# Attention keys and values made in the opening of phase one and kept in memory; two low halves of weights on GpSimd

## What was changed

The keys and values are made right behind the first transposes of phase one, by 8 and 16 fp32 matmuls in the `joint` banks, biased, stored to memory and read back in phase two (8 transfers for the keys at o = 12, 12 for the values at o = 13). Their weights and the context are loaded ahead of `wv`, `wr` and `wrc`. The v product of the first tile goes to `joint` and not to `ring`. The low halves of `wr` and `wrc` are made on GpSimd. ScalarE and VectorE get a new order in the opening. What phase two did for keys and values is gone, and the halves of `vd_raw` are made somewhat earlier there.

```diff
--- before.py
+++ after.py
...
 
         def sb(name, shape, dt=F32):
-            return ctx.enter_context(nc.sbuf_tensor("a_" + name, shape, dt))
+            tensor = ctx.enter_context(nc.sbuf_tensor("a_" + name, shape, dt))
+            at["a_" + name] = nc.sbuf_base - 4 * math.prod(shape[1:])
...
 
+        xwv = over("xwv", "a_wt_hi", [P, M, C])
+        xwk = nc.alloc_sbuf_tensor_at("a_xwk", [P, M, C], F32, offset=at["a_wt_hi"] + 4 * M * C)
+        context = over("context", "a_sm", [P, M, B * KEYS])
+        bv = over("bv", "a_dl", [P, C])
+        keys_out = over("keys_out", "a_aa", [P, M, B * KEYS])
+        values_out = over("values_out", "w2", [KEYS, B, C])
+
         def col(name, m):
             i = COLS.index(name) * M + m
...
             sp.dma_start(cols[:], io["cols"]).then_inc(consts_in.sem, 16)
             for i, name in enumerate(("wk", "wv", "wr", "wrc")):
                 sp.dma_start(RAW[i], io[name].rearrange("(m p) n -> p m n", p=P)).then_inc(raw_in[i].sem, 16)
+                if i == 0:
+                    sp.dma_start(context[:], io["ctx"].rearrange("(m p) k -> p m k", p=P)
+                                 ).then_inc(context_in.sem, 16)
+                    sp.dma_start(xwv[:], io["xwv"].rearrange("(m p) n -> p m n", p=P)).then_inc(xwv_in.sem, 16)
+                    sp.dma_start(bv[:], io["bv"].to_broadcast([P, C])).then_inc(context_in.sem, 16)
+                    sp.dma_start(xwk[:], io["xwk"].rearrange("(m p) n -> p m n", p=P)).then_inc(xwk_in.sem, 16)
 
             def early(i):
                 sp.dma_start(EARLY_RAW[i], io["wkc"][:, i * C:(i + 1) * C].rearrange("(m p) n -> p m n", p=P)
...
                             last.then_inc(joint_ready.sem, 1)
                     last.then_inc(wt_used.sem, 1)
 
...
+                            last = split_product(nc, to[n][:], st, mvg, kb == 0, kb == M - 1)
                         if hf == 1 and n < 3:
                             last.then_inc(ready.sem, 1)
...
+
+            def keys_and_values():
+
+                pe.wait_ge(context_in.sem, 32)
+                pe.wait_ge(xwv_in.sem, 16)
+                for b in range(B):
+                    for m in range(M):
+                        last = nc.tensor.matmul(joint[b][0:KEYS, :], context[:, m, b * KEYS:(b + 1) * KEYS],
+                                                xwv[:, m], start=m == 0, stop=m == M - 1)
+                    last.then_inc(values_ready.sem, 1)
+                pe.wait_ge(xwk_in.sem, 16)
+                for g in range(M):
+                    for m in range(M):
+                        last = nc.tensor.matmul(joint[2 + g % 2][:, g // 2 * B * KEYS:(g // 2 + 1) * B * KEYS],
+                                                xwk[:, m, g * P:(g + 1) * P], context[:, m],
+                                                start=m == 0, stop=m == M - 1)
+                    last.then_inc(keys_ready.sem, 1)
...
 
             for s in (used["rc"], wt_used, h2_ready):
                 s.give_places(pe)
             pe.wait_ge(consts_in.sem, 32)
             xn_ready[0].item(pe, 0, 0, 1)
             transposes(xn, xt_ready, lambda n: None)
+            keys_and_values()
             pe.wait_ge(w_lo_ready.sem, 1)
             mixed(0, 0, "k", WK, False, lambda n: xt_taken.item(pe, 0, 0, n), k_ready)
             pe.wait_ge(w_lo_ready.sem, 2)
-            mixed(0, 0, "v", WV, False, lambda n: k_taken.item(pe, 0, 0, n), v_ready)
-            pe.wait_ge(w_lo_ready.sem, 3)
-            mixed(0, 0, "r", WR, True, lambda n: v_taken.item(pe, 0, 0, n), r_ready)
-            pe.wait_ge(w_lo_ready.sem, 4)
+            pe.wait_ge(values_taken.sem, B)
+            pe.wait_ge(keys_taken.sem, M)
+            mixed(0, 0, "v", WV, False, lambda n: None, v_ready, joint)
+            pe.wait_ge(w_lo_aside.sem, 1)
+            mixed(0, 0, "r", WR, True, lambda n: k_taken.item(pe, 0, 0, n), r_ready)
+            pe.wait_ge(w_lo_aside.sem, 2)
+            v_taken.item(pe, 0, 0, M)
 
             def period(q, b, nxt):
...
                 else:
                     used[name].item(act, q, b, 2)
 
-            def take(q, b, name, ready, taken, to, free=lambda m: None):
+            def take(q, b, name, ready, taken, to, source=ring, free=lambda m: None):
                 for m in range(M):
                     free(m)
                     product_done(q, b, name, ready, m)
-                    nc.scalar.copy(to[:, m], ring[m][:]).then_inc(taken.sem, 1)
+                    nc.scalar.copy(to[:, m], source[m][:]).then_inc(taken.sem, 1)
 
             def take_r(q, b):
                 for t in range(T):
...
 
+            def keys():
+                act.wait_ge(keys_ready.sem, M)
+                for g in range(M):
+                    nc.scalar.activation(keys_out[:, g], joint[2 + g % 2][:, g // 2 * B * KEYS:(g // 2 + 1) * B * KEYS],
+                                         ACT.Identity, bias=col("bk", g)).then_inc(keys_taken.sem, 1)
+
+            def store_keys_and_values():
+                act.wait_ge(keys_taken.sem, M)
+                act.dma_start(scratch["k"], keys_out[:]).then_inc(keys_stored.sem, 16)
+                act.wait_ge(values_taken.sem, B)
+                act.dma_start(scratch["v"].rearrange("b k c -> k b c"), values_out[:]).then_inc(values_stored.sem, 16)
+
             def next_front():
 
...
             weight_high(0)
-            weight_high(1)
             to_h(0, 0, xt_ready, xt_taken, 0, "ln1_g", "ln1_b")
             pre(0, 0, "k", 0, lambda hf: None)
             pre(0, 0, "k", 1, lambda hf: None)
+            high(0, 0, "k", 0, lambda hf: None)
             pre(0, 0, "v", 0, lambda hf: None)
-            high(0, 0, "k", 0, lambda hf: None)
-            act.wait_ge(w_lo_ready.sem, 2)
-            weight_high(2)
             high(0, 0, "k", 1, lambda hf: None)
+            weight_high(1)
             pre(0, 0, "v", 1, lambda hf: None)
-            wt_high(0, 0, 0, 1)
             high(0, 0, "v", 0, lambda hf: used["k"].item(act, 0, 0, hf + 1))
             pre(0, 0, "r", 0, lambda hf: used["k"].item(act, 0, 0, hf + 1))
+            keys()
+            high(0, 0, "v", 1, lambda hf: used["k"].item(act, 0, 0, hf + 1))
+            act.wait_ge(w_lo_ready.sem, 2)
+            take(0, 0, "k", k_ready, k_taken, k[:, 0], ring)
+            weight_high(2)
+            pre(0, 0, "r", 1, lambda hf: used["k"].item(act, 0, 0, hf + 1))
+            store_keys_and_values()
+            high(0, 0, "r", 0, lambda hf: used["v"].item(act, 0, 0, hf + 1))
+            exp_under_max(0, 0, 0)
+            act.wait_ge(values_ready.sem, B)
+            wt_high(0, 0, 0, 1)
+            weight_high(3)
+            high(0, 0, "r", 1, lambda hf: used["v"].item(act, 0, 0, hf + 1))
+            log_of_sum(0, 0, 0)
+            act.wait_ge(w_lo_aside.sem, 1)
+            take(0, 0, "v", v_ready, v_taken, v, joint)
             wt_high(0, 0, 1, 1)
-            take(0, 0, "k", k_ready, k_taken, k[:, 0])
-            weight_high(3)
-            high(0, 0, "v", 1, lambda hf: used["k"].item(act, 0, 0, hf + 1))
+            exp_of_steps(0, 0, 0)
             wt_high(0, 0, 2, 1)
-            exp_under_max(0, 0, 0)
-            pre(0, 0, "r", 1, lambda hf: used["k"].item(act, 0, 0, hf + 1))
-            act.wait_ge(w_lo_ready.sem, 4)
-            high(0, 0, "r", 0, lambda hf: used["v"].item(act, 0, 0, hf + 1))
-            log_of_sum(0, 0, 0)
-            high(0, 0, "r", 1, lambda hf: used["v"].item(act, 0, 0, hf + 1))
-            take(0, 0, "v", v_ready, v_taken, v)
-            exp_of_steps(0, 0, 0)
+            share_of_first(0, 0, 0)
             wt_high(0, 0, 3, 1)
-            share_of_first(0, 0, 0)
+            act.wait_ge(w_lo_aside.sem, 2)
             take_r(0, 0)
+            act.wait_ge(values_stored.sem, 16)
 
             def period(q, b, nxt):
                 to_h(q, nxt, xt_ready, xt_taken, 0, "ln1_g", "ln1_b")
...
 
+            def weight_low(i):
+                pool.wait_ge(raw_in[i].sem, 16)
+                pool.wait_ge(w_hi_ready.sem, i + 1)
+                nc.gpsimd.tensor_tensor(w_lo[:, i], RAW[i], w_hi[:, i].bitcast(F32), ALU.subtract
+                                        ).then_inc(w_lo_aside.sem, 1)
+
             root(0, 0, 0)
+            weight_low(2)
+            weight_low(3)
             periods(pool, period, closing)
 
         @block.vector
...
 
+            def value_bias(b):
+                if b == 0:
+                    dve.wait_ge(context_in.sem, 32)
+                dve.wait_ge(values_ready.sem, b + 1)
+                nc.vector.tensor_tensor(values_out[:, b], joint[b][0:KEYS, :], bv[0:KEYS, :], ALU.add
+                                        ).then_inc(values_taken.sem, 1)
+
             def remaining_ratios():
...
             weight_low(0)
-            weight_low(1)
             mix(0, 0, "k", 0)
             low(0, 0, "k", 0)
             mix(0, 0, "k", 1)
+            low(0, 0, "k", 1)
             mix(0, 0, "v", 0)
-            low(0, 0, "k", 1)
```

(154 more changed lines are left out.)

## The program it belongs to

```python
def _L0_xattn_ref(query, key, value, Wq, bq, Wk, bk, Wv, bv, Wo, bo):   # key = value = ctx_1024, 2 x 77 x 512
    q = _split_heads(query @ Wq.T + bq)
    k = _split_heads(key @ Wk.T + bk)
    v = _split_heads(value @ Wv.T + bv)
    scores = jnp.einsum('bhnd,bhmd->bhnm', q, k)
    attn = jax.nn.softmax(scores, axis=-1)
    out = jnp.einsum('bhnm,bhmd->bhnd', attn, v)
    ...
    return out @ Wo.T + bo
...
h = layer_norm(x, ln1_g, ln1_b)
k = time_shift(h, mix_k) @ Wk_t.T
v = time_shift(h, mix_v) @ Wv_t.T
r = jax.nn.sigmoid(time_shift(h, mix_r) @ Wr_t.T)
wkv_out, new_state = wkv(w, time_first, k, v)
```

## Where the time went without the edit

| | |
|---|---|
| median of 3 runs | 2029.68 us (2025.72 to 2030.25) |
| the profiled execution | 2028.9 us, span 2026.8 us |
| busy: PE, DVE, ACT, POOL | 96%, 75%, 58%, 9% of the span |
| PE, DVE busy in 40 to 50 us | 8.12, 9.93 of 10 us |
| PE, DVE busy in 100 to 110 us | 10.00, 10.00 of 10 us |
| PE, DVE busy in 1475 to 1485 us | 10.00, 4.54 of 10 us |
| GpSimd subtraction or sum of 128x2048 f32 | 4.6 us |

### Its profile

How to read it: one execution, slowest core, us unless ns; L and a number is a source line. 1 busy time by engine, 2 the same in 40 slices (tenths; PEclk the granted TensorE clock), 3 DMA queues, 4 the chain that set the end, 5 groups by cost and what they waited for, 6 DMA issues and landing times.

```text
span 2026.8 us, 25310 instructions
## 1 busy us (share of the span) xinstructions
PE 1942.6 (96%) x9056; PEld 1604.9 (79%) x9056; DVE 1514.0 (75%) x2326; ACT 1172.0 (58%) x2568; POOL 183.4 (9%) x105
## 2 busy tenths in 40 slices
PE   5999999999999998999999999999997999999988
PEld 4788888888888877888888888888786887788876
DVE  7999999999898986655555655555457777787787
ACT  6777777777878766323223222232256777766772
POOL 0000000000000000010110101011012111110131
PEclk9999999999999999999999999999998999999999
DMA  4143434353524366514224052331630111110121
GB/s 168 61 165 127 168 124 171 100 192 99 198 104 166 125 216 236 182 57 131 97 91 167 25 184 71 118 134 54 227 95 14 55 68 68 68 51 27 59 68 47
DMA packets 116098, 231.99 MB, mean 114 GB/s; under 512 B 12379, under 2 KB 13147, under 8 KB 112901
## 3 DMA queue, kind: packets, MB, share of 16 engines
q1 hardware_dynamic: 101365, 196.80, 28.8%
q10 hardware_dynamic: 14608, 33.58, 4.3%
HBM read 179.68 MB, written 50.66 MB: 114 GB/s over the span
## 4 chain that ended last, share of the span: by engine, by line
PE 48%; issue 6%; ACT 3%; DVE 3%; POOL 1%; SPq 0%; DMA 0%; POOLq 0%; ACTq 0%; DVEq 0%
PE b_wide L87 7%; PE b_wide L89 7%; PE b_wide L88 7%; PE b_pair L89 6%; PE b_pair L87 6%; PE b_pair L88 6%; ACT c_pr L1804 2%; PE b_spare L87 2%; PE b_spare L89 2%; PE b_spare L88 2%; PE b_bias_sum L88 1%; PE b_bias_sum L89 1%; PE b_bias_sum L87 1%; PE b_wide L1525 1%; SPq L1275 0%
## 5 line engine op out<-in xcount | busy, mean ns | idle before, releaser
L1932 ACT ACTIVATE b_relu<-b_wide 128x512 f32<-128x512 f32 x128 | 76.6, 599 | 481.1 <-PE b_wide L89 481.1
L2366 DVE TENSOR_TENSOR b_sq<-b_relu 128x512 f32<-128x512 f32 x128 | 89.7, 700 | 211.6 <-ACT b_relu L1932 211.6
L87 PE MATMUL a_joint<-a_wt_hi 128*128 128x512 f32 x512 | 203.6, 398 | 9.8 <-DVE a_wt_lo L805 9.8
L87 PE MATMUL b_wide<-in_hi,w_hi 128*128 128x512 f32 x512 | 200.9, 392 | 3.5 <-DVE b_ones L2327 3.5
L89 PE MATMUL a_joint<-a_wt_hi,a_wt_lo 128*128 128x512 f32 x512 | 201.1, 393 | 0.0
L88 PE MATMUL a_joint<-a_wt_lo,a_wt_hi 128*128 128x512 f32 x512 | 201.0, 393 | 0.0
L89 PE MATMUL b_wide<-in_hi,w_lo 128*128 128x512 f32 x512 | 199.9, 390 | 0.0
L88 PE MATMUL b_wide<-in_lo,w_hi 128*128 128x512 f32 x512 | 199.9, 390 | 0.0
L87 PE MATMUL b_pair<-b_wv_hi,sq_hi 128*128 128x512 f32 x512 | 199.3, 389 | 0.0
L89 PE MATMUL b_pair<-b_wv_hi,b_sq_lo 128*128 128x512 f32 x512 | 199.2, 389 | 0.0
L88 PE MATMUL b_pair<-b_wv_lo,sq_hi 128*128 128x512 f32 x512 | 199.2, 389 | 0.0
(11 more groups left out here) (324 smaller groups left out, 4808.0 us busy)
## 6 DMA issues: line engine op xcount, KB each, us to landing
a_wt<-w_dram SPq DMA_DIRECT2D x128, 512.0 KB, 3.6
w<-w_dram SPq DMA_DIRECT2D x128, 256.0 KB, 2.8
a_x<-x_dram SPq DMA_DIRECT2D x8, 1024.0 KB, 5.4
h_scratch<-a_h ACTq DMA_DIRECT2D x8, 1024.0 KB, 4.5
x_scratch<-a_x ACTq DMA_DIRECT2D x8, 1024.0 KB, 6.2
wc_scratch<-a_k ACTq DMA_DIRECT2D x32, 256.0 KB, 4.7
rc_scratch<-a_going ACTq DMA_DIRECT2D x32, 256.0 KB, 2.0
x<-x_scratch SPq DMA_DIRECT2D x32, 256.0 KB, 6.1
```

What stands on the lines that cost most here:

```text
L87: nc.tensor.matmul(out, s_hi, m_hi, start=start, stop=False)
L1932: nc.scalar.activation(relu[:, o % 2], wide[o % 2][:], ACT.Relu).then_inc(relu_done.sem, 1)
L2366: nc.vector.tensor_tensor(sq[:, o % 2], relu[:, o % 2], relu[:, o % 2], ALU.mult).then_inc(sq_done.sem, 1)
```

## A guess before measuring

The prediction took TensorE to bound both the opening and phase two's last tile: 12.8 us removed, less 3 us for the stall, less 3 us in the opening, about 7 us faster, 2022.8 us, range 2016 to 2029.5 us.

## Timing with the edit

Run time stayed within half a per cent, up by 0.28%.

The changed kernel takes 2034.87 us (median of 8 runs, 2031.73 to 2036.98), the kernel before 2029.55 us in the same comparison (8 runs, 2025.72 to 2030.25). The ratio is 1.0028, with a 95% interval of 1.002 to 1.0037: 5.3 us slower, beyond the measurement's uncertainty.

The account below looks back on a forecast made before the run.

Parts of the forecast that it names:

- 3 us were forecast: Opening: the first joint low half, and TensorE with it, comes later by about the k product's delay, plus 3 us.
- The matmuls and a wait leave phase two: 12.8 us.: Phase two's last tile: 7.2 us value matmuls, 4.5 us key matmuls and a 1.5 us wait go, about 0.4 us overlapping.
- The transfers ahead of the w2 loads stall TensorE: 2 to 6 us, 3 us in the sum.: Phase two's last tile: SyncE's 8 more transfers delay the w2 load; TensorE stalls 2 to 6 us, plus 3 us.
- k starts 3.5 us later since 11 us of matmuls don't fit a gap of 7 us, and TensorE loses 3 us by it.: Opening: 11 us of matmuls exceed a 7.05 us gap; k starts about 3.5 us later, near 28 us; plus 3 us.
- The first joint low half comes later by the new order and the later k product together, up to 8 us in the worst case.: Opening: low half, before at 62.2 us, slips about as much as k; 8 us if ScalarE's and VectorE's new order delays it.
- The worst case: Both places: new order delays first joint low half by 8 us, SyncE's transfers stall TensorE for 6 us, giving 2031 us.
- GpSimd's 4.6 us for a low half just fits, and VectorE is relieved of two subtractions.: Opening: GpSimd's 4.6 us low half fits; VectorE loses two 2.3 us subtractions, gains two short bias sums, waits for casts.

## Review

### Why the prediction was wrong

The forecast was 7 us faster (2022.8 us, with 2029.5 us as the upper bound). The kernel came out 5.3 us slower, at 2034.87 us.

**The main cause of the outcome: the opening loses 10.6 us where 3 us were forecast, and the largest part of that comes from the two low halves on GpSimd.** While GpSimd made them, VectorE stood still. A tensor_scalar of 0.7 us took 4.98 us and a copy of two columns took 4.45 us, both ending with GpSimd's instruction: 8.6 us of VectorE's time for two subtractions that it does itself in 2.3 us each. VectorE was the engine that TensorE waited for there (6.80 us ahead of the first joint matmul), so moving work off it this way made it slower. With both subtractions back on VectorE and nothing else changed, the first low half of the joint weights came 4.2 us earlier, and the kernel took 2029.27 us, level with the one before (ratio 1.0002, 0.9993 to 1.0011). With the subtractions left out altogether the first joint low half came 6.0 us earlier, and the kernel took 2030.96 us.

This is what the Trainium skill, page SBUF — State Buffer, section Who interferes with whom, says of the port pair that the two engines share: a VectorE instruction in a two-port mode, which copy and tensor_scalar can enter, contends with GpSimd, and whoever issues first has the pair for its whole instruction while the other is blocked. The trace agrees: the tensor_scalar took 4.98 us instead of 0.7 us, to the end of GpSimd's instruction. The section also says that a VectorE instruction with two SBUF inputs contends with a GpSimd instruction that reads SBUF, and the product of two inputs shown below agrees, with 1.77 us instead of 0.69 us.

VectorE's two timelines give the rest of the 10.6 us. The first low half of v starts at the same time in both kernels, at 35.17 us in the changed one and here in the kernel before:

```profile
35.21 1.22 DVE L720 TENSOR_TENSOR a_mixf_lo<-a_mixf,a_mix_hi 128x1024 fp32r<-128x1024 f32 x1
```

Between it and the first joint low half the changed kernel has the two stops (8.6 us), two groups of mixing that VectorE had already done by then in the kernel before (2.7 us), the two bias sums of the values (1.2 us) and a wait of 0.4 us, and one subtraction less (2.2 us), which comes to the 10.6 us but for rounding. The mixing came late because VectorE, in its new order, stood 4.88 us for a cast that waited for the later k product. Whether another order would have saved it was not tested.

The medians alone don't rank the causes. With the 8 key transfers issued by ScalarE alone the kernel took 2030.09 us, and with 6 of the 24 key and value matmuls alone 2029.17 us: each of these also brings it level with the kernel before.

Point by point:

- *The matmuls and a wait leave phase two: 12.8 us.* Right within 0.3 us. With the stall nearly gone (the key transfers issued by ScalarE) phase two was 10.8 us shorter than before, with 1.08 us of stall and 0.6 us of a new wait for ScalarE's bias row left in it: 12.5 us.
- *The transfers ahead of the w2 loads stall TensorE: 2 to 6 us, 3 us in the sum.* The mechanism was right and the term too small. The stall was 4.41 us, and what it drew after it was left out of the sum: TensorE's granted clock was 0.64 and 0.93 in the next two stretches of 4 us, an estimated 1.7 us more (4 x 0.36 + 4 x 0.07), and the bias row's 0.6 us. That is 6.7 us; phase two lost 8.5 us (12.8 less the 4.3 us by which it got shorter). Of the 1.8 us between, 0.7 us is a longer wait at the start of phase two (4.2 us against 3.5 us), and the rest has no cause put to it. The 8 key transfers were most of the loss: issued by ScalarE, the stall was 1.08 us and phase two 6.5 us shorter than in the changed kernel.
- *k starts 3.5 us later since 11 us of matmuls don't fit a gap of 7 us, and TensorE loses 3 us by it.* Right in kind, and the size near: k started 4.0 us later, at 28.25 us, but the v product behind it only 2.5 us later (39.28 us against 36.74 us), as the k product had begun at the lower clock in the kernel before (0.50 in 22 to 26 us) and ran at 1.00 now. With 6 of the 24 matmuls the first joint low half came 3.6 us earlier.
- *The first joint low half comes later by the new order and the later k product together, up to 8 us in the worst case.* The worst case named a delay of VectorE and was too small: 10.6 us. It looked for it in the order of the work, which has a part of about 2.7 us, and not in GpSimd.
- *GpSimd's 4.6 us for a low half just fits, and VectorE is relieved of two subtractions.* This is the step that failed. It asked only whether GpSimd would be ready in time for TensorE (it was: the first was done at 50.0 us, ahead of the r product at 53.79 us), and put the cost for VectorE at nothing. It was 8.6 us of standing still. The profile before had the sign of the opposite. In VectorE's and GpSimd's timelines of the kernel before:

```profile
1490.40 2.30 DVE L2321 TENSOR_TENSOR c_wq_lo<-c_wq_raw,c_wq_hi 128x1024 fp32r<-128x1024 f32 x1
1492.63 1.77 DVE L2366 TENSOR_TENSOR b_sq<-b_relu 128x512 f32<-128x512 f32 x1
1494.44 0.69 DVE L2384 TENSOR_TENSOR b_sq_lo<-b_sq,sq_hi 128x512 fp32r<-128x512 f32 x1
...
1489.97 1.66 POOL L2109 TENSOR_TENSOR b_acc<-b_acc,b_b 1x512 f32<-1x512 f32 x1 [14.73 <-DVE b_acc L2380]
1492.36 1.50 POOL L2112 TENSOR_TENSOR c_acc_lo<-b_acc,c_acc_hi 128x512 fp32r<-128x512 f32 x1 [0.73 <-ACT c_acc_hi L1929]
```

  A product of 0.69 us took 1.77 us and ended 0.5 us behind GpSimd's instruction (1492.36 + 1.50 = 1493.86 us).

With both the subtractions and three quarters of the matmuls out, the first joint low half stood at 61.73 us, against 62.21 us in the kernel before. These two are large enough for the whole loss, but that run also spared VectorE 4.6 us of subtractions which the kernel before had, so it doesn't show that they are all. With the subtractions on VectorE and the key transfers on ScalarE, nothing left out, the kernel took 2025.50 us, 0.9978 (0.9969 to 0.9987) of the kernel before: the move of keys and values is worth 4.4 us with the order as it is, and the placing of the low halves and of the transfers had cost 9.4 us.

What stays open: between the first joint matmul and phase two the distance grew by 2.0 us in the profiled execution. The same stretch, of which the experiments change nothing, varied from 733 to 739 us over the profiled executions, so no cause is put to it. It may also be a part of why the spans of the two profiled executions are 7.4 us apart and the medians 5.3 us.

### What to carry to other kernels

An engine that looks idle isn't free to its neighbour: before VectorE work goes to GpSimd, look in the trace at what VectorE runs meanwhile, and whether its instructions beside a GpSimd instruction are longer than their kind; here VectorE had no idle time to hide it in, and 4.6 us on GpSimd cost it 4.3 us, more than the 2.3 us of doing the work itself. Small transfers cost issue time in the stream of the engine that issues them (0.6 to 0.8 us each here), so put them behind the loads that the path waits for, or on another engine's queue. And price a long stall of TensorE with the stretch at the lower clock that follows it (about 1.7 us behind 4.41 us here).

### What the runs showed of the hardware

- A copy of 128x2 on VectorE, 0.17 us alone, took 4.45 us beside a GpSimd subtraction of 128x2048: the small instruction waited as long as a large one (4.98 us for 128x1024), to the end of GpSimd's. GpSimd seems to wait too: begun at 44.48 us, inside a VectorE subtraction of 44.32 to 45.55 us, its subtraction took 5.53 us, the other one 4.59 us.
- Such a wait is counted as the instruction's own busy time; VectorE's busy share of 40 to 60 us was 19.52 of 20 us in the changed kernel, and 8.6 us of that were waits.
- SyncE took 10.0 us to issue 12 transfers of 12.5 to 38.5 KB, and 5.12 us for 8 of 38.5 KB, where a plain load of 1 MB took 0.43 us.
- TensorE's granted clock stayed at 1.00 behind gaps of 1.08 us and 2.52 us. Behind gaps of 3.54 us and 4.41 us it was 0.65 and 0.64 over the stretch of 4 us in which TensorE started again, and the 48 matmuls of the k product took 12.6 us behind the gap of 3.54 us, against 11.0 us at 1.00 throughout.
